# One layer of a graph network with experts: the plan and the splits of the experts' weights moved into the experts' stage, and four smaller moves of loads

## The chip, the cores and the metric

One Trainium2 chip, of which one core runs the whole program. The metric is the device time of one execution in microseconds. TensorE (PE in the rows), VectorE (DVE), ScalarE (ACT), GpSimd (POOL) and SyncE (SP) run their own instruction lists and meet through semaphores. SP and POOL issue the DMAs of this kernel.

## The reference, cut to what matters

```python
xn = layernorm(x)                                   # x: 6250 x 256, f32
h_all = einsum('ni,rio->nro', xn, weight)           # 20 relations
agg = segment_sum(h_all[src, rel] * norm, dst)      # 200000 edges, sorted by dst
x1 = x + relu(agg) + attention(xn) @ Wproj.T + bproj    # second-order kernel attention, 8 heads
H = gelu(layernorm(x1) @ W1 + b1)                   # 256 -> 1024, exact gelu
probs = softmax(H @ Wg + bg)                        # 8 experts
e = argmax(probs)                                   # one expert for each node
out = x1 + probs[e] * (H @ Wd[e] + bd[e])           # Wd: 8 x 1024 x 256
```

All in f32. For f32 accuracy TensorE gets each factor as a rounded high part (type fp32r, a copy on ACT) and a low part (raw minus high, a subtraction on DVE), and sums three products: high by high, high by low, low by high.

## The kernel before, in words

The 6250 nodes are 49 tiles of 128. The stages follow each other; each is a `block` in which every engine has its own code, and an engine that ends its part waits for the others before the next block.

1. `edges` loads the lists `dst`, `src`, `rel` and `norm` (on SP, in that order, then the 5 MB of `weight`), turns them to f32 on DVE and transposes them on TensorE into tables of windows, indices and norms. DVE begins when all lists have landed (14 transfers).
2. `relations` computes `h_all` for a tile in ten chunks of 512 columns (`CH`, six matmuls each) and stores it to `table`. Its preamble splits `weight` in ten pieces, `w_high` on ACT (L358) and `w_low` on DVE (L406). Then `split(1, 0)` makes the halves of the first tile's input `xT` (L352, L398), and only then can TensorE begin (L445). Five banks of PSUM hold chunks, so chunk 5 needs chunk 0 emptied (L307): ACT empties the even chunks, DVE the odd ones, both in `body`, behind the preamble. The transposes of the next tile (`turn`, L430) stand behind chunk 6.
3. Gathers of the edges' messages beside the attention (`moments`, `readout`), until 2770 us.
4. `gate` handles seven batches of seven tiles. `centre` adds the aggregate to `x1` (L1411, needs the x1 load of the batch, L1288) and centres it, ACT squares it (L1343), `normalise` scales it, SP stores the pair (normalised, x1) to `rows` (L1296), TensorE turns it and multiplies it by W1 (`inner`, L1515), ACT takes the gelu (L1382). Of batch b+1, the centring and normalising run beside the matmuls of batch b. In ACT's list the square of b+1 stands behind the seventh gelu of b, and what follows waits with it. SP's list is: W1, Wg, b1, bg, x1 of batch 0, bd, five slices of Wd, and then in turn a store and an x1 load. `keep.stage` holds W1 first and the five slices after it.
5. `plan` finds from the counts per expert which expert each of the 56 slots of 128 nodes has (`keep.which`) and where its list begins (`keep.offs`), splits the eight slices of Wd (ACT L1613, DVE L1621), three of which it loads first, and ends with a block boundary.
6. `experts` takes the slots in 14 rounds of four. For each slot SP reads an offset from `keep.offs` (L1690) and loads the list (L1691), POOL turns it to indices (L1702) and gathers 128 rows of 2 KB (L1705). TensorE turns the round's rows (L1788), computes eight chunks of the hidden layer (`hidden`, L1802), each followed two chunks later by the product with Wd (`project`, L1816). ACT does the gelu and the high half of each chunk (L1738, L1742), DVE the low half (L1772). TensorE picks the expert's columns of Wd by a register: at the head of each round it reads four numbers from `keep.which` with four `value_load`s (L1822). The next round's `turn` is in the middle of the current one, and its `split` at its end.

The order of the work is written out by hand everywhere.

## Time and profile before

| what | value |
|---|---|
| median of 3 runs | 3501.96 us (3498.52 to 3504.72) |
| the profiled execution | 3507.29 us, its span 3505.7 us |
| PE busy | 3147.3 us (90%) |
| DVE, ACT, POOL busy | 1899.2, 875.6, 1709.1 us |
| mean granted clock of PE | 0.935 of full speed |
| longest single idle time of PE | 55.7 us, before the experts' first transposes |

PE is busy for nine tenths of the span, and the slices of the page show where it is not: the first (4), and those from 2700 us on (5, 8, 9, 9, 3, 8). The stages that the change touches are these; the long middle part (relations after the first tile, gathers, attention) keeps its code.

### The profile page before, as it was taken

To read this page: it belongs to the slowest core of one execution; us is meant where nothing else is said; L and a number is where in the kernel's file an instruction comes from. 1 tells how busy PE (TensorE), PEld (TensorE's weight loads), DVE (VectorE), ACT (ScalarE), POOL (GpSimd) and SP (SyncE) were. 2 spreads that over 40 slices of the span, in tenths; PEclk is the share of its full clock that TensorE was granted. 3 is DMA by queue.
4 is the path that set the end of the run, shared out by engine and by line. 5 is a ranking of instruction groups with operands and counts; after the bars stand their busy time and mean duration, and the time that the engine had idled before them with its cause. 6 is when DMAs were issued, how large, how long until landed. Compare 5 with 4: busy or idle time off the path is not lost. (4 is left out here: it accounts for less than half of the span.)

```text
span 3505.7 us, 61393 instructions
## 1 busy us (share of the span) xinstructions
PE 3147.3 (90%) x20567; PEld 2650.6 (76%) x20567; DVE 1899.2 (54%) x4269; ACT 875.6 (25%) x1732; POOL 1709.1 (49%) x1868
## 2 busy tenths in 40 slices
PE   4999999969888888889999999999999589938998
PEld 3888888846555555589999999999999567727887
DVE  5444444448877777756555555555555344333433
ACT  2222222221101000012222222222222145434443
POOL 0000000027777777767777777777777302222332
PEclk8999999989999999969999999999999789869999
DMA  3444444443333333334434343434343432121221
GB/s 133 190 203 203 190 200 207 190 174 102 104 104 104 104 103 105 103 89 116 115 114 117 113 116 113 117 113 116 113 117 113 128 114 75 42 72 54 60 66 30
DMA packets 147302, 415.85 MB, mean 119 GB/s; under 512 B 41858, under 2 KB 75130, under 8 KB 140946
## 3 DMA queue, kind: packets, MB, share of 16 engines
q0 software_dynamic: 86432, 233.63, 23.3%
q1 hardware_dynamic: 60786, 181.17, 13.3%
q8 instruction: 44, 0.72, 0.1%
q14 instruction: 40, 0.33, 0.0%
HBM read 260.04 MB, written 155.57 MB: 119 GB/s over the span
## 5 line engine op out<-in xcount | busy, mean ns | idle before, releaser
L507 POOL DMA_INDIRECT k_ring<-table,k_idxT x1548 | 1477.1, 954 | 543.4 <-issue 461.5
L445 PE MATMUL r_acc<-r_w_high,r_xT 128*128 128x512 f32 x1960 | 537.6, 393 | 11.4 <-DVE r_xT L398 11.4
L551 PE MATMUL g_queries_sum<-g_queries_hot,k_ring 128*128 128x64 f32 x3920 | 487.7, 279 | 24.0 <-DMA k_ring<-table,k_idxT 18.7
L551 PEld LDWEIGHTS g_queries_sum<-g_queries_hot,k_ring 128*128 128x128 f32 x3920 | 472.4, 197 | 29.1 <-issue 22.9
L925 ACT COPY q_fT<-q_turned 128x512 f32<-128x512 f32 x441 | 255.2, 587 | 832.2 <-PE q_turned L1037 832.2
L445 PEld LDWEIGHTS r_acc<-r_w_high,r_xT 128*128 128x128 f32 x1960 | 365.3, 188 | 86.0 <-issue 11.7
L1049 PE MATMUL q_y<-k_mom,q_fT 128*128 128x66 f32 x3136 | 423.6, 280 | 0.0
L1049 PEld LDWEIGHTS q_y<-k_mom,q_fT 128*128 128x128 f32 x3136 | 397.7, 199 | 17.3 <-issue 17.3
L551 PEld LDWEIGHTS m_turn<-g_keys_hot,k_ring 128*128 128x128 f32 x2352 | 280.4, 195 | 106.5 <-DVE k_aggT L560 50.5
L551 PE MATMUL m_turn<-g_keys_hot,k_ring 128*128 128x64 f32 x2352 | 299.4, 282 | 55.7 <-DMA k_ring<-table,k_idxT 52.6
L318 POOL DMA_DIRECT2D r_x<-in_x_dram x48 | 26.1, 543 | 655.3 <-PE r_turned L430 617.6
L307 DVE COPY k_aggT<-r_acc 128x512 f32<-128x512 f32 x245 | 169.1, 690 | 321.2 <-PE r_acc L445 321.2
L445 PE MATMUL r_acc<-r_w_low,r_xT 128*128 128x512 f32 x980 | 303.4, 391 | 0.0
L307 ACT COPY k_aggT<-r_acc 128x512 f32<-128x512 f32 x245 | 143.9, 587 | 507.7 <-PE r_acc L445 507.7
L611 DVE TENSOR_TENSOR q_qq<-q_qd,q_beside 128x1024 f32<-128x1024 f32 x196 | 238.3, 1217 | 55.1 <-PE q_turned L1037 49.0
L611 DVE TENSOR_TENSOR m_kk<-m_kd,m_beside 128x1024 f32<-128x1024 f32 x196 | 238.6, 1217 | 50.3 <-PE m_acc L805 43.8
L1037 PE MATMUL q_turned<-k_ident,q_qq 128*128 128x128 f32 x1568 | 246.6, 289 | 5.7 <-DVE q_qq L611 5.3
L803 PE MATMUL m_acc<-m_kk,m_v 128*33 128x512 f32 (+1 forms) x784 | 230.1, 670 | 15.3 <-POOL k_momw L673 15.3
L1037 PEld LDWEIGHTS q_turned<-k_ident,q_qq 128*128 128x128 f32 x1568 | 203.7, 160 | 17.5 <-DVE q_qq L611 5.7
L445 PEld LDWEIGHTS r_acc<-r_w_low,r_xT 128*128 128x128 f32 x980 | 184.5, 188 | 39.4
L560 DVE TENSOR_TENSOR k_aggT<-k_aggT,g_queries_sum 128x128 f32 x245 | 69.9, 285 | 243.1 <-PE g_queries_sum L551 243.0
L1772 DVE TENSOR_TENSOR f_h_low<-f_hp,f_h_high 128x512 fp32r<-128x512 f32 x112 | 76.1, 689 | 210.8 <-ACT f_h_high L1742 210.8
(278 smaller groups left out, 4287.1 us busy)
## 6 DMA issues: line engine op xcount, KB each, us to landing
table<-k_aggT SPq DMA_DIRECT2D x48, 2560.0 KB, 7.5
k_ring<-table,k_idxT POOLq DMA_INDIRECT x1568
rows<-n_both SPq DMA_DIRECT2D x7, 1792.0 KB, 6.7
k_stage<-in_L_ffn_Wd_dram SPq DMA_DIRECT2D x8, 1024.0 KB, 7.1
x<-q_res SPq DMA_DIRECT2D x49, 128.0 KB
n_both<-x SPq DMA_DIRECT2D x7, 896.0 KB, 5.2
r_x<-in_x_dram POOLq DMA_DIRECT2D x48, 128.0 KB, 2.3
q_x<-in_x_dram SPq DMA_DIRECT2D x48, 128.0 KB
```

What stands on the lines that cost most here:

```text
L307: copy(rows[:, k, c * 512:(c + 1) * 512], acc[:, c % BANKS, :]).then_inc(emptied[c % 2], 1)
L318: pool.dma_start(xs[:, k, :], x[bass.ds((n - 1) * P, P), :]).then_inc(loaded[k], 16)
L445: last = nc.tensor.matmul(acc[:, c % BANKS, :], xT[:, k, a, kc, :], w[:, kc, c * RPC:(c + 1) * RPC, :].rearrange("p r o -> p (r o)"), star ...
L507: self.nc.gpsimd.indirect_dma_start(self.rows[:, slot, t, :], None, self.table, bass.IndirectOffsetOnAxis(ap=self.keep.idxT[:, col:col + 1 ...
L551: last = self.nc.tensor.matmul(self.sums[j][:, k * WIN:(k + 1) * WIN], self.rows[:, slot, t, k * P:(k + 1) * P], self.hot[:, j, t, :], sta ...
L560: self.nc.vector.tensor_tensor(self.keep.aggT[:, :, bass.ds(node, WIN)], self.keep.aggT[:, :, bass.ds(node, WIN)], self.sums[j].rearrange( ...
L611: nc.vector.tensor_tensor(out[:, hp * n:(hp + 1) * n].rearrange("p (h s d) -> p h s d", s=SHIFTS, d=D), plain, shifted, ALU.mult).then_inc ...
L803: last = nc.tensor.matmul(acc[p0:p0 + DV, hp, :], v1[0:m, h, :], kk[0:m, h * n:(h + 1) * n], start=first, stop=is_last(i), skip_group_chec ...
L925: nc.scalar.copy(fT[:, b % RING], turned[:, b % 2]).then_inc(copied, 1)
L1037: last = nc.tensor.transpose(turned[:, b % 2, n, :], a, keep.ident[:])
L1049: last = nc.tensor.matmul(y[:, hp * DV2:(hp + 1) * DV2], fT[:, b % RING, n, :], m, start=False, stop=(b == FCH - 1), skip_group_check=True)
L1772: nc.vector.tensor_tensor(h_low[:, m % H_RING, :], hp[:, m % 2, :], h_high[:, m % H_RING, :].bitcast(F32), ALU.subtract).then_inc(h_low_re ...
```

## The change

Five edits.

- `edges`: the tails of `dst` (`top`) are loaded behind `dst` and ahead of `src`; `dst` and `top` have a semaphore of their own, and DVE works on them first (minimum, maximum, window offsets) and computes `idx` from `src` and `rel` after that.
- `relations`: `split(1, 0)` stands behind the first of the ten pieces on ACT and on DVE.
- `gate`: SP loads x1 of batch 0 and W1 (into `w1_raw`, at the addresses of `w1_low`) at once, without the wait for POOL's constants. The slices of Wd go one by one behind the x1 load of each batch, `bd` in batch 5. `stage` is gone; a slice is loaded to where its low half will stand.
- `plan` is no longer a block. Its 18 small DVE operations open DVE's part of `experts` (their scratch is in row 0 of ring places 8 to 11 of `xs`), SP starts its lists when they are done (`planned`), the first five splits come behind them on DVE, and at once on ACT. The last three slices are loaded by SP ahead of the lists of slots 4, 8 and 12 and split in round 0 behind chunks 2, 3 and 4. TensorE waits in round 0 for each chunk's low half.
- TensorE reads the four experts of a round by one `load` into four registers.

```diff
 def edges:                       # SP
             sp.wait_ge(padded, 5)
-            for k in ("dst", "src", "rel"):
-                load(sp, raw[k], named[k])
-            tail(sp, top, dst)
-            load(sp, nrm, norm)
+            load(sp, raw["dst"], dst, dst_loaded)
+            tail(sp, top, dst, dst_loaded)
+            for k in ("src", "rel"):
+                load(sp, raw[k], named[k], loaded)
+            load(sp, nrm, norm, loaded)
...
-            v.wait_ge(loaded, 16 * 14)
+            v.wait_ge(dst_loaded, 16 * 5)
             step.mark(nc.vector.tensor_copy(dstf[:], raw["dst"][:]))
...
-            step.mark(nc.vector.tensor_scalar(idx[:], raw["src"][:], float(RELS), None, ALU.mult))
-            step.wait()
-            step.mark(nc.vector.tensor_tensor(idx[:], idx[:], raw["rel"][:], ALU.add))
...
             nc.vector.tensor_reduce(wide[:], span[:], AX_X, ALU.add).then_inc(ready, 1)
+            v.wait_ge(loaded, 16 * 9)
+            step(nc.vector.tensor_scalar(idx[:], raw["src"][:], float(RELS), None, ALU.mult))
+            nc.vector.tensor_tensor(idx[:], idx[:], raw["rel"][:], ALU.add).then_inc(ready, 1)
 def relations:                   # ACT; the same two lines on DVE
             for c in range(CH):
                 nc.scalar.copy(piece(w_high, c), piece(keep.weight, c)).then_inc(high_ready, 1)
-            split(1, 0)
+                if c == 0:
+                    split(1, 0)
 def gate:                        # SP
+            load_x1(0)
+            sp.dma_start(keep.w1_raw[:], W1.rearrange("(k p) h -> p k h", p=P)).then_inc(loaded, 16)
             sp.wait_ge(consts, n_consts)
-            for dst, a in ((keep.stage[:, 0]..., W1...),
-                           (wg[:, :, 0:EXP], Wg...),
+            for dst, a in ((wg[:, :, 0:EXP], Wg...),
...
             for b in range(batches):
-                after(sp, stored, 16 * b)
-                sp.dma_start(both[:, :, 1, :], x1[batch(b), :]...).then_inc(x1_loaded, 16)
-                if b == 0:
-                    sp.dma_start(keep.bd[:], bd...).then_inc(keep.wd_loaded, 16)
-                    sp.wait_ge(x_low_ready, 1)
-                    for c in range(STAGE):
-                        sp.dma_start(keep.stage[:, c]..., Wd[:, c * P:(c + 1) * P, :]...)
                 sp.wait_ge(xn_ready, b + 1)
                 sp.dma_start(rows_flat[batch(b), :]..., both[:]...).then_inc(stored, 16)
+                if b + 1 < batches:
+                    sp.wait_ge(stored, 16 * (b + 1))
+                    load_x1(b + 1)
+                if b < STAGE:
+                    sp.wait_ge(x1_loaded, 16 * (b + 2))
+                    sp.dma_start(keep.wd_raw[b]..., Wd[:, b * P:(b + 1) * P, :]...)
+                elif b == STAGE:
+                    sp.dma_start(keep.bd[:], bd...).then_inc(keep.wd_loaded, 16)
 def experts:                     # SP
+            sp.wait_ge(planned, 2)
             for t in range(SLOTS):
+                if t in (ROUND, 2 * ROUND, 3 * ROUND):
+                    c = STAGE + t // ROUND - 1
+                    sp.dma_start(keep.wd_raw[c]..., Wd[:, c * P:(c + 1) * P, :]...)
...                               # ACT
+            def high(c):
+                if c >= STAGE:
+                    act.wait_ge(keep.wd_loaded, 16 * (HC + 1))
+                nc.scalar.copy(keep.wd_high[:, c, :], keep.wd_raw[c]).then_inc(wd_high_ready, 1)
             act.wait_ge(keep.b1_ready, 1)
+            for c in range(STAGE):
+                high(c)
             split(0)
...                               # ACT and, with low, DVE: in the loop over chunks
+                if r == 0 and LAG <= c < LAG + HC - STAGE:
+                    high(STAGE + c - LAG)
...                               # DVE
+            plan()
+            for c in range(STAGE):
+                low(c)
+            v.wait_ge(planned, 2)
             split(0)
...                               # TensorE, in project
+                if r == 0:
+                    pe.wait_ge(wd_low_ready, c + 1)
...
+            def choose(r):
+                pe.load(expert_regs[r % 2], keep.which[0:1, r * ROUND:(r + 1) * ROUND])
+                return [pe.snap(expert_regs[r % 2][j], min_val=0, max_val=EXP - 1) for j in range(ROUND)]
             turn(0)
+            pe.wait_ge(planned, 2)
             for r in range(ROUNDS):
-                chosen = [pe.value_load(keep.which[0:1, r * ROUND + j:r * ROUND + j + 1], ...)
-                          for j in range(ROUND)]
+                chosen = choose(r)
```

PE at the head of round 1, before: `k_which` is the list of experts, `f_y` the sums of the previous round, `f_hp` the hidden layer of this one.

```order
L1816 MATMUL f_y<-k_wd_high,f_h_low 128x256
L1822 TENSOR_LOAD k_which
L1822 ISA x2
L1822 TENSOR_LOAD k_which
L1822 ISA x2
L1822 TENSOR_LOAD k_which
L1822 ISA x2
L1822 TENSOR_LOAD k_which
L1822 ISA x2
L1802 MATMUL f_hp<-f_x_high,k_w_high 128x512 x2
L1802 MATMUL f_hp<-f_x_high,k_w_low 128x512 x2
```

The same place after the change (round 0, whose rows are those of every round):

```order
L1792 MATMUL f_turned<-k_ident,f_xs 128x128 x8
L1829 TENSOR_LOAD k_which
L1830 ISA
L1806 MATMUL f_hp<-f_x_high,k_w_high 128x512 x2
L1806 MATMUL f_hp<-f_x_high,k_w_low 128x512 x2
L1806 MATMUL f_hp<-f_x_low,k_w_high 128x512 x2
```

Three of the four loads are gone from between the matmuls, and with them all but one of the rows that stand with them.

SP in the gate's stage, from its first DMA, before (`n_both` is the batch's x1 and normalised rows, `k_stage` W1 and then Wd, `x` the x1 in memory):

```order
L1284 DMA k_stage<-in_L_ffn_W_dram 128x2x1024
L1284 DMA n_wg<-in_L_ffn_Wg_dram 128x8x8
L1284 DMA n_b1r<-in_L_ffn_b_dram 8x128
L1284 DMA n_bg<-in_L_ffn_bg_dram 128x8
L1288 DMA n_both<-x 128x7x256
L1290 DMA k_bd<-in_L_ffn_bd_dram 128x2048
L1293 DMA k_stage<-in_L_ffn_Wd_dram 128x8x256 x5
L1296 DMA rows<-n_both 128x7x512
L1288 DMA n_both<-x 128x7x256
```

And after (`k_w_raw` is the new place of W1, `k_wd_raw_early` that of the five slices):

```order
L1286 DMA n_both<-x 128x7x256
L1288 DMA k_w_raw<-in_L_ffn_W_dram 128x2x1024
L1292 DMA n_wg<-in_L_ffn_Wg_dram 128x8x8
L1292 DMA n_b1r<-in_L_ffn_b_dram 8x128
L1292 DMA n_bg<-in_L_ffn_bg_dram 128x8
L1295 DMA rows<-n_both 128x7x512
L1286 DMA n_both<-x 128x7x256
L1303 DMA k_wd_raw_early<-in_L_ffn_Wd_dram 128x8x256
L1295 DMA rows<-n_both 128x7x512
```

x1 and W1 head the list, and nothing large stands any longer between the first x1 load and the first store.

DVE from the end of the plan to the first chunks of the experts, before (`c_o` are sums of the plan, `f_h_low` the low halves of the hidden layer):

```order
L1643 TENSOR_SCALAR k_which<-c_o 1x56
L1644 TENSOR_REDUCE c_o<-c_pgap 1x56
L1645 TENSOR_TENSOR c_o<-c_o,c_hundreds 1x56
L1646 TENSOR_SCALAR k_offs<-c_o 1x56
L1621 TENSOR_TENSOR k_wd_low<-k_stage,k_wd_high 128x2048 x5
L134 UNCONDITIONAL_BRANCH
L1746 UNCONDITIONAL_BRANCH
L1750 TENSOR_TENSOR f_x_low<-f_turned,f_x_high 128x1024
L1772 TENSOR_TENSOR f_h_low<-f_hp,f_h_high 128x512 x8
```

And after (the plan's scratch is now called `f_xs`):

```order
L1760 TENSOR_SCALAR k_which<-f_xs 1x56
L1761 TENSOR_REDUCE f_xs<-f_xs 1x56
L1762 TENSOR_TENSOR f_xs<-f_xs 1x56
L1763 TENSOR_SCALAR k_offs<-f_xs 1x56
L1732 TENSOR_TENSOR k_wd_low_early<-k_wd_raw_early,k_wd_high 128x2048 x5
L1711 TENSOR_TENSOR f_x_low<-f_turned,f_x_high 128x1024
L1774 TENSOR_TENSOR f_h_low<-f_hp,f_h_high 128x512 x3
L1732 TENSOR_TENSOR k_wd_low_late<-k_wd_raw_late,k_wd_high 128x2048
L1774 TENSOR_TENSOR f_h_low<-f_hp,f_h_high 128x512
L1732 TENSOR_TENSOR k_wd_low_late<-k_wd_raw_late,k_wd_high 128x2048
L1774 TENSOR_TENSOR f_h_low<-f_hp,f_h_high 128x512
```

The plan's end is now ahead of all slices on DVE, the two block boundaries are gone, and the last three slices stand between the chunks of round 0.

## Rows read from the trace of the kernel before

**Rows 1.** Busy time by stretch: us, each engine (x count), PEclk, DMA share, GB/s.
```profile
2805.60:2847.62 42.02, 31.17 (x148) 24.61 (x148) 14.18 (x15) 17.62 (x24) 0.00 (x0) 0.81 0.47 162
2847.62:2882.27 34.65, 33.86 (x198) 27.39 (x198) 16.56 (x27) 19.25 (x27) 0.00 (x0) 0.95 0.24 80
3124.45:3496.70 372.25, 338.92 (x2128) 300.17 (x2128) 139.90 (x230) 154.16 (x239) 111.06 (x153) 0.99 0.19 55
```

**Rows 2.** Timeline, edges stage, DVE: start us, us, instruction, [idle before <-releaser].
```profile
15.71 1.23 DVE L219 CAST k_xnT<-k_xnT 128x2048 f32<-128x2048 int32 x1 [15.56 <-DMA k_xnT<-in_edge_weight_dram]
...
20.65 2.28 DVE L225 TENSOR_REDUCE e_low<-k_xnT 128x4 f32<-128x2048 f32 x1
...
29.34 0.55 DVE L237 CAST k_base<-e_rows 1x392 int32<-1x392 f32 x1 [1.99 <-PE e_count L254]
```

**Rows 3.** Busy time by stretch, while the edge lists load (last column GB/s).
```profile
6.00:8.00 2.00, 0.00 (x0) 0.00 (x0) 0.00 (x0) 0.00 (x0) 0.00 (x0) 1.00 1.04 383
```

**Rows 4.** Timeline, first tile of the relations' stage.
```profile
49.78 11.44 DVE L406 TENSOR_TENSOR r_w_low<-k_aggT,r_w_high 128x1024 fp32r<-128x1024 f32 x10
...
61.98 1.19 PE L445 MATMUL r_acc<-r_w_high,r_xT 128*128 128x512 f32 x2 [11.37 <-DVE r_xT L398]
...
67.17 0.69 DVE L307 COPY k_aggT<-r_acc 128x512 f32<-128x512 f32 x1 [5.29 <-PE r_acc L445]
...
69.90 0.69 DVE L307 COPY k_aggT<-r_acc 128x512 f32<-128x512 f32 x1 [1.14 <-PE r_acc L445]
...
72.77 0.35 DVE L390 TENSOR_SCALAR r_x<-r_x,r_inv 128x256 f32<-128x256 f32 x1
```

**Rows 5.** Timeline, start of the gate's stage.
```profile
2782.14 1.90 ACT L1368 CAST k_w_high<-k_stage 128x2048 fp32r<-128x2048 f32 x1 [18.92 <-DMA n_bg<-in_L_ffn_bg_dram]
...
2784.37 2.02 DVE L1411 TENSOR_TENSOR n_both<-n_both,n_tp 128x1792 f32<-128x1792 f32 x1 [12.54 <-DMA n_both<-x]
...
2792.82 2.01 DVE L1419 TENSOR_REDUCE n_var<-n_both 128x7 f32<-128x1792 f32 x1
```

**Rows 6.** The seven x1 loads (L1288), issue to landing.
```profile
DMA to landing us min/median/max: 4.9/5.2/6.3
```

**Rows 7.** The seven stores of `rows` (L1296), issue to landing.
```profile
DMA to landing us min/median/max: 6.3/6.7/14.3
```

**Rows 8.** Timeline, the gate's batch 0.
```profile
2820.89 2.02 DVE L1411 TENSOR_TENSOR n_both<-n_both,n_tp 128x1792 f32<-128x1792 f32 x1 [14.44 <-DMA n_both<-x]
...
2829.53 1.11 PE L1515 MATMUL n_hp<-n_x_high,k_w_high 128*128 128x448 f32 x2 [7.61 <-ACT n_h L1382]
```

**Rows 9.** Timeline, from the gate to the first expert matmul.
```profile
3082.66 9.10 ACT L1613 CAST k_wd_high<-k_stage 128x2048 fp32r<-128x2048 f32 x5 [22.46 <-PEq L134]
...
3091.20 0.15 DVE L1626 TENSOR_TENSOR c_taken<-k_ends,k_start 1x8 f32<-1x8 f32 x1
...
3096.39 0.18 DVE L1646 TENSOR_SCALAR k_offs<-c_o 1x56 int32<-1x56 f32 x1
3096.49 11.08 DVE L1621 TENSOR_TENSOR k_wd_low<-k_stage,k_wd_high 128x2048 fp32r<-128x2048 f32 x5
...
3108.89 12.38 SPq L1691 DMA_DIRECT2D f_om<-order  x12
...
3124.45 1.97 PE L1788 MATMUL f_turned<-k_ident,f_xs 128*128 128x128 f32 x8 [55.74 <-DMA f_xs<-rows,f_node]
```

**Rows 10.** Waits of PE in the experts' stage: us in total, times, longest.
```profile
PE f_hp L1802 <- issue: 20.2, 13, 1.7
```

**Rows 11.** Register loads on PE's sequencer in 3469 to 3470.4: ns min/median/max, starts.
```profile
L1822 PEldq TENSOR_LOAD <-k_which x3: 296/296/306, 3469.1 to 3470.4; - x3
```

**Rows 12.** Chain of waits, end of the last but one round.
```profile
3470.24 1.50 issue
```

**Rows 13.** Load of five registers at once (L540, DVE's sequencer) in 2000 to 2030.
```profile
L540 DVEq TENSOR_LOAD <-k_base x2: 1184/1186/1187, 2003.7 to 2027.1; - x2
```

**Rows 14.** DMA issue to landing of the three late Wd slices (L1604).
```profile
DMA to landing us min/median/max: 5.0/5.8/6.6
```

More of the change, by code:

```diff
@@ L1367, in _ @@
             act.wait_ge(loaded, 64)
-            nc.scalar.copy(keep.w1_high[:], keep.stage[:, 0].rearrange("p (k h) -> p k h", k=KC)).then_inc(x_high_ready, 1)
+            nc.scalar.copy(keep.w1_high[:], keep.w1_raw[:]).then_inc(x_high_ready, 1)
             act.wait_ge(b1_turned, 1)
@@ L1656, with experts @@
 assert SLOTS % ROUND == 0
-def experts(nc, keep, rows, order, out):
+def experts(nc, keep, rows, order, Wd, out):
     with Scope(nc) as s:
```

160 lines of the change are left out of this document (77 added, 83 removed).

## The prediction

> **What bounds the kernel now.** I read the busy shares and the forty slices first, then the busy time by stretch, then the timeline of each place that the diff touches, and last the chain of waits with the groups of waits. TensorE is the bound: it is busy nine tenths of the span, and the chain of the experts' stage is nearly all TensorE. So a change pays only where TensorE stands idle, and there it pays in full, because the stages follow each other and an earlier start is carried to the end. Six such places lie in the diff: the edges' stage (TensorE has almost nothing to do), the first tile of the relations [rows 4], the start of the gate [rows 5], the gate's batch 0, 42.02 us where the next batch takes 34.65 [rows 1], the 55.7 us ahead of the experts [rows 9], and 13 pauses between the 14 rounds, 20.2 us in all [rows 10]. The rest of the kernel is not touched.
>
> **Edges first by destination.** DVE waits until 15.71 for all lists [rows 2]. While they load, 383 GB/s flow [rows 3]; a list of 0.79 MB then takes 2.1 us, and three lists fewer stand ahead of DVE: it starts 6.2 us earlier, at about 9.5. The order of SP's queue is kept, only the two small tails of `top` move up. The pair of operations for `idx` takes about 3.3 us (20.65 less 15.71, less the casts of 1.23 and of a quarter of that) and is moved, not removed. Before, DVE waited 1.99 us for TensorE's `rows` and `count` ahead of 29.34; now `idx` lies there and covers them. Sum 6.2 + 2.0 = **8.2 us**. The other lists have landed at 15.7 and DVE asks for them at about 17.7. Bounds: if `dst` lands only with the rest, the 2.0 alone; if the other two lists stood in its way at no point and the start is earlier still, 10. I take 8.2, by the measured rate. `weight` is behind all this on the same queue in both versions and keeps its time; ACT asks for it some 6 us after it, by my estimate, so it doesn't take over.
>
> **First tile behind piece 0.** A piece is 1.14 us on DVE (11.44 for ten) and TensorE starts 0.8 us after the last, at 61.98 [rows 4]. Now it can start at 49.78 + 1.14 + 0.8 = 51.7, 10.3 earlier. It doesn't keep that. Chunks take TensorE 1.37 us (two between the emptyings at 67.17 and 69.90), so the pieces stay ahead. But DVE empties chunk 1 only when its ten pieces are done, now at 62.0, and the second tile is centred and scaled behind that. From this emptying to the end of the scaling were 73.12 - 67.17 = 5.95, of which 1.14 was a wait for TensorE that is gone: 4.8. The scaling ends at 66.8 and not at 73.1, and the second tile's transposes, which stand in TensorE's list behind chunk 6, wait for it (a new wait of about 2 us). **6.3 us.** Bounds: 4 (TensorE at the low clock longer), 10.3 (no such wait).
>
> **Gate, x1 first.** DVE waits for x1 until 2784.37, 12.54 us after its last work [rows 5]. SP now issues that load when the block opens, near 2770.3; an x1 load takes 5.2 us [rows 6], and the transposes that it is added to end about then: the add starts at 2776. The add, the sum and the centring are three operations of 2.02 and a small one: 2782.3. ACT's square stands behind the 1.90 of `w1_high`, which waits for the small loads. These landed at 2782.1; they are issued behind x1 and W1 now, 0.4 us sooner and with less data in the way, and I put them at 2781: the square starts at 2783.1, not at 2790.7, and the reduction on 2792.82 moves to 2785.3. **7.5 us.** Bounds: 5 (x1 and W1 share the bandwidth and x1 lands 2 us later), 8.4.
>
> **Gate, batch 0.** Before, the first store of `rows` stood behind 5 MB of Wd and took up to 14.3 us where the others take 6.3 to 6.7 [rows 7]; the x1 load of batch 1 waited for it, and DVE stood 14.44 us until 2820.89 [rows 8]. ACT reached the square of batch 1 and held the gelus behind it, so TensorE stood 7.61 us and then ran for a while at the lower of its clocks (1.2 GHz; the batch's mean is 0.81 of full, the next one's 0.95 [rows 1]), which I price at 2.2 us by estimate. Without the five slices the store lands 6.7 us after it is issued, the load 5.2 later, and the square is ready when ACT comes to it. 7.6 + 2.2 less the 0.8 that TensorE waits at this place in other batches: **9.0 us**, 33.0 for the batch. It may be a little shorter than 34.65, since batch 0 has no selection or count of an earlier batch. The slices now follow one x1 load each; 1 MB needs 5.8 us [rows 14] of a gap of more than 20, so no store meets them. Bounds 7 to 10.3.
>
> **From the gate to the experts.** Before: five casts of 1.82 on ACT from 3082.66, three subtractions on DVE, the plan from 3091.20 to 3096.57 (5.4 us), five more subtractions of 2.2, two block boundaries, and the lists from 3108.89; TensorE starts at 3124.45 [rows 9]. Now the plan opens the block: from 3083.0 (POOL's small constant first) to 3088.4, the first list 0.7 later with its register, at 3089.1: 19.8 us earlier. The five subtractions end at 3099.5, under the gathers, and TensorE's first transposes come at 3104.7 if all else keeps its time. Something is put beside it, though. SP issues a list each 1.03 us (12.38 for 12) and three slices stand between them, at about 3093, 3098 and 3102; their data meets the gathers of round 0, and DVE's subtractions lie beside POOL's index casts. I take 1.5 us for this. In round 0, ACT has 1.4 + 1.8 us of work in three chunks and DVE 1.25 + 2.2 [rows 1, 9], against 3.3 for a chunk: 0.3 us more. The slices have landed by 3108.1 [rows 14], and ACT asks for them behind chunk 2, eight microseconds or more after the transposes (estimate). 19.8 - 1.8 = **18.0 us**. Bounds: 10 (below), 19.8.
>
> The Trainium skill, DMA: Bandwidth & Descriptors, section Queues, rings and completion order, says that a DMA's semaphore rises on an engine only after all earlier writes of that engine, in whichever queue. By that rule a gather's end also waits for the slices' parts on the same engines. The skill's GPSIMD Engine Reference, section Specifications, says that GpSimd shares its SBUF interfaces with VectorE and is held up by instructions with two SBUF inputs, which the subtractions are. Neither is in the sum; both would be a way to the rival "crowded entry" below. No row here shows them.
>
> **Four registers by one load.** TensorE's sequencer reads one number in 0.296 us, and with what follows each load the starts are 0.65 apart: 3469.1 to 3470.4 for three [rows 11]. Four take it to 3471.7, while TensorE has finished at 3470.24 and stands 1.50 us [rows 12]; 20.2 / 13 = 1.55 on average [rows 10]. DVE's load of five registers takes 1.186 us [rows 13]; with the 0.296 of one, four are 0.96 on a straight line. From 3469.1 that is 3470.1, before TensorE is done; I leave 0.15 us. 1.4 x 13 = **18.2 us**. The halves that the next chunk needs are ready about 0.8 us before, so nothing else is late there; the wait for the first low half stays. Bounds: 0 (each register costs as before) and 20.2.
>
> **Sum.** 8.2 + 6.3 + 7.5 + 9.0 + 18.0 + 18.2 = 67.2. From the profiled execution, 3507.3, that is 3440; its time lies 5.3 above the median of the runs, and the moves don't depend on that, so from 3501.96: **3435**.
>
> **Rivals.**
> - *The pause stays.* The four-register load costs what four loads cost. For it: DVE's row shows that time grows with the registers. Against it: the straight line gives 0.96 and not 2.6. 3435 + 18 = 3453.
> - *Crowded entry.* Each of the first four casts on POOL waits for a subtraction, up to 2.2 us, and the fourth gather for a slice. 4 x 2.2 + 1.5 = 10.3 instead of 1.5: 3444. For it: all are in the same 10 us. Against it: POOL's and DVE's work lies side by side in all the gathers before.
> - *Loads don't come by their order.* `dst` lands with the other lists (-6), x1 with W1 (-2.5): 3443. For it: the engines of the queues are shared. Against it: rates near 383 GB/s leave little to share.
> - *Slower.* With fewer pauses TensorE's granted clock falls in the experts' stage. The place is the 372 us with 339 busy at 0.99 [rows 1]. At 0.80, 339 x (0.99 / 0.80 - 1) = 80 us: 3515. It decides from a mean clock of about 0.83. Against it: the clock in the rows is low after pauses, not in dense stretches.
>
> **How the numbers follow.** Forecast 0.67, pause stays 0.10, crowded entry 0.12, loads' order 0.08, slower 0.02, other 0.01. The forecast's own range is 3425 to 3444; two rivals lie in or at it, and the pause's 3453 is kept in: 3424 to 3454. A difference under 0.2% (7 us) can't be told from none: faster 0.97, same 0.01, slower 0.02.
>
> **What would show it.** In the changed profile: base copy on DVE near 21; relations' first matmul near 52 and a new wait of 2 us ahead of the second tile's transposes; the gate's first add 8 us earlier than its stage's old place; batch 0 near 33 us without a wait of TensorE over 1 us; 23 us or so from the block's opening to the experts' first transposes; pauses between rounds near 0.15 us. If TensorE waits for ACT or DVE in round 0 for more than 2 us, or if the pauses are 1 us, the prediction is wrong there.

## The result, and the profile after

The changed kernel takes **3424.62 us** in the median of 4 runs (3420.09 to 3427.25), the kernel before 3500.24 on the same chip: a ratio of 0.9782, with a 95% interval of 0.9765 to 0.9799, or 75.6 us less. Two later comparisons gave 77.9 and 65.8 us less. Forecast were 3435 and 67.2 less: the measured median lies 0.4 us under the forecast's own range of 3425 to 3444, and 0.6 us above the lower end of the wide one. The profiled execution took 3425.74 us, with a span of 3424.1.

Each stage has one row at which it can be cut in both traces. The table gives the time between two such rows.

| stretch | before | after | gain | forecast |
|---|---|---|---|---|
| edges, to the relations' first reduction | 44.39 | 36.18 | 8.2 | 8.2 |
| from there to the load that follows the relations | 703.31 | 695.95 | 7.4 | 6.3 |
| moments and readout (untouched) | 2022.33 | 2016.37 | 6.0 | 0 |
| gate's opening to the low part of x | 33.33 | 24.57 | 8.8 | 7.5 |
| batch 0 (low part of x to low part of x) | 42.12 | 31.79 | 10.3 | 9.0 |
| later batches (only SP's loads changed) | 237.18 | 232.83 | 4.35 | 0 |
| experts' opening to first transposes | 41.79 | 29.24 | 12.55 | 18.0 |
| first transposes to the end | 381.25 | 357.17 | 24.1 | 18.2 |

The rows give 81.6 in all (the two spans differ by 81.6), the medians 75.6. The six stretches that the change touches give 71.3. The two others need an explanation of their own. In moments and readout no instruction was changed. In the later batches the change put SP's loads of the Wd slices beside the work, and left every other engine's work as it was. The experiments come back to both.

**Edges.** The timeline of DVE after, which answers to [rows 2]:

```profile
8.94 1.23 DVE L220 CAST k_xnT<-k_xnT 128x2048 f32<-128x2048 int32 x1 [8.79 <-DMA e_top<-in_dst_dram]
...
20.63 0.55 DVE L238 CAST k_base<-e_rows 1x392 int32<-1x392 f32 x1
...
36.18 0.42 DVE L383 TENSOR_REDUCE r_total<-r_x 128x1 f32<-128x256 f32 x1 [3.38 <-DMA r_x<-in_x_dram]
```

DVE starts at 8.94 and not at 15.71, released by the small tail of the destinations, and the base copy has lost its wait: it comes 8.7 us earlier. Of this 0.5 is lost again to longer waits for TensorE's transposes, before the first reduction, 8.2 earlier.

**Relations.** The timeline of TensorE after, against [rows 4]:

```profile
43.69 1.19 PE L450 MATMUL r_acc<-r_w_high,r_xT 128*128 128x512 f32 x2 [1.30 <-DVE r_xT L402]
...
54.84 0.70 PE L450 MATMUL r_acc<-r_w_high,r_xT 128*128 128x512 f32 x2 [0.92 <-DVE k_aggT L310]
...
58.18 0.44 PE L435 MATMUL r_turned<-k_ident,r_x 128*128 128x128 f32 x2 [1.71 <-DVE r_x L394]
```

The start is 18.3 earlier, 8.2 of it owed to the edges, and of the other 10.1 2.6 are given back in two waits for DVE: 0.92 for the emptying of chunk 1, and 1.71 for the second tile's scaling. Before, the same transposes came without a wait, 0.67 us behind the scaling's end at 73.12:

```profile
73.79 0.38 PE L430 MATMUL r_turned<-k_ident,r_x 128*128 128x128 f32 x2
```

From 73.79 to 58.18 are 15.6 us, the gain of both stretches together.

**Gate.** The timeline of DVE after, against [rows 5, 8]; the block opens at 2748.50:

```profile
2754.08 2.02 DVE L1420 TENSOR_TENSOR n_both<-n_both,n_tp 128x1792 f32<-128x1792 f32 x1 [3.79 <-DMA n_both<-x]
...
2762.54 2.01 DVE L1428 TENSOR_REDUCE n_var<-n_both 128x7 f32<-128x1792 f32 x1
...
2779.64 2.02 DVE L1420 TENSOR_TENSOR n_both<-n_both,n_tp 128x1792 f32<-128x1792 f32 x1 [3.47 <-PE n_tp L1507]
```

The add of batch 1 no longer waits for a DMA but for TensorE's transposes. The longest store of `rows`, 14.3 us in [rows 7], is gone (issue to landing of the seven stores after):

```profile
DMA to landing us min/median/max: 6.4/6.7/6.8
```

Busy time by stretch, batch 0 of the gate after, against the first row of [rows 1] (us, each engine with its count, granted clock, DMA share, GB/s):

```profile
2775.31:2807.00 31.69, 27.83 (x148) 22.02 (x148) 14.18 (x15) 17.41 (x24) 0.00 (x0) 0.96 0.44 150
```

The same 148 instructions keep TensorE 27.83 us where they kept it 31.17: the clock is 0.96 and not 0.81. Its longest wait within the batch is 0.4 us, where it was 7.61.

**Entry of the experts.** Timeline of all engines after, against [rows 9]; the block opens at 3037.69:

```profile
3037.69 9.10 ACT L1688 CAST k_wd_high<-k_wd_raw_early 128x2048 fp32r<-128x2048 f32 x5 [22.15 <-PEq L134]
...
3043.19 11.08 DVE L1732 TENSOR_TENSOR k_wd_low_early<-k_wd_raw_early,k_wd_high 128x2048 fp32r<-128x2048 f32 x5
3044.29 3.68 SPq L1641 DMA_DIRECT2D f_om<-order  x4
...
3049.49 4.84 POOL L1652 CAST f_node<-f_om 128x1 int32<-128x1 f32 x1 [11.62 <-DMA f_om<-order]
...
3055.16 1.01 POOL L1655 DMA_INDIRECT f_xs<-rows,f_node  x1 [0.83 <-POOL f_node L1652]
3056.18 0.20 POOL L1652 CAST f_node<-f_om 128x1 int32<-128x1 f32 x1
...
3061.09 0.96 POOL L1655 DMA_INDIRECT f_xs<-rows,f_node  x1 [0.79 <-POOL f_node L1652]
...
3066.93 1.97 PE L1792 MATMUL f_turned<-k_ident,f_xs 128*128 128x128 f32 x8 [42.50 <-DMA f_xs<-rows,f_node]
```

The first list goes out 6.6 us behind the opening, where 6.4 were forecast. Then one cast of 128 numbers on POOL takes 4.84 us, while the next takes 0.20, and it ends at 3054.33, within 0.1 us of DVE's last subtraction (3043.19 + 11.08 = 3054.27). And the fourth gather, issued at 3061.09, is awaited until 3066.93, 5.84 us.

**Rounds.** TensorE's waits from 3067 to the end (us in total, times, longest), against [rows 10], and its register loads, against [rows 11]:

```profile
PE f_turned L1792 <- DMA f_xs<-rows,f_node: 42.5, 1, 42.5
PE f_hp L1806 <- DVE f_h_low L1774: 10.2, 15, 0.8
PE f_hp L1806 <- DVE f_x_low L1711: 2.5, 1, 2.5
```

```profile
L1829 PEldq TENSOR_LOAD <-k_which x14: 328/336/348, 3066.9 to 3389.3; - x14
```

The line "issue" with its 20.2 us is gone as a whole. The load of four registers takes 0.336 us, and one such load stands in each of the 14 rounds. The wait of 2.5 us for DVE in round 0 was 2.5 us before the change too, so the late splits in that round did not bring it.

Where two rounds meet, TensorE's last product of one and first product of the next, before and then after:

```profile
3469.97 0.28 PE L1816 MATMUL f_y<-k_wd_high,f_h_low 128*128 x1
3471.75 0.70 PE L1802 MATMUL f_hp<-f_x_high,k_w_high 128*128 128x512 f32 x2 [1.50 <-issue]
```

```profile
3390.16 0.28 PE L1822 MATMUL f_y<-k_wd_high,f_h_low 128*128 x1
3390.28 0.62 PE L1806 MATMUL f_hp<-f_x_high,k_w_high 128*128 128x512 f32 x2
```

The record of a product is 0.28 us long, but the next one starts 0.12 us after it began. From start to start the meeting took 1.78 us and now takes 0.12. So it cost 1.66 us more here, and not only the 1.50 that stand idle between the two records.

### The profile page after: what moved, and what is told of

It reads as the page before. It is cut to its first block and busy times, and to the rows that moved or that the text cites. A ratio compares the mean times of both kernels' runs of the same rounds, so it can differ in the third digit from the quotient of the medians.

```text
span 3424.1 us, 61240 instructions
## 1 busy us (share of the span) xinstructions
PE 3139.2 (92%) x20567; PEld 2645.5 (77%) x20567; DVE 1898.7 (55%) x4269; ACT 875.3 (26%) x1732; POOL 1708.5 (50%) x1868
## 5 line engine op out<-in xcount | busy, mean ns | idle before, releaser
L556 PE MATMUL g_queries_sum<-g_queries_hot,k_ring 128*128 128x64 f32 x3920 | 483.2, 278 | 19.2 <-DMA k_ring<-table,k_idxT 15.8
L556 PEld LDWEIGHTS g_queries_sum<-g_queries_hot,k_ring 128*128 128x128 f32 x3920 | 467.8, 196 | 24.1 <-issue 16.5
```

The lines of the kernel that those rows point to most:

```text
L556: last = self.nc.tensor.matmul(self.sums[j][:, k * WIN:(k + 1) * WIN], self.rows[:, slot, t, k * P:(k + 1) * P], self.hot[:, j, t, :], sta ...
```

## The experiments

### One load of four registers, alone

```
-                chosen = [pe.value_load(keep.which[0:1, r * ROUND + j:...], ...) for j in range(ROUND)]
+                pe.load(expert_regs[r % 2], keep.which[0:1, r * ROUND:(r + 1) * ROUND])
+                chosen = [pe.snap(expert_regs[r % 2][j], ...) for j in range(ROUND)]
```

> The kernel before, with one edit of the change alone: TensorE's four slot registers of a round come by one load of four instead of four loads. Theory A (the prediction's sum): 1.4 us a round for 13 rounds, so 18 us less than the kernel before, about 0.9948 of its time. Theory B (the load of four costs hardly more than a load of one, as the profile of the changed kernel reads, 0.34 us): the whole pause of about 1.7 us goes in each round, and what lies beside it hides nothing, so 22 to 24 us less, 0.9935. Theory C (the pause belongs to something else of the change, the plan's new place for instance): no change, 1.000.

Measured: 3479.89 us (3479.67 to 3481.68) against 3503.48, a ratio of 0.9933 with an interval of 0.9917 to 0.9950: 23.6 us less, theory B. From the first transposes to the end 357.94 us instead of 381.25, 23.3 less, and no "issue" among the waits. So 23.3 of the 24.1 us from the first transposes on belong to the load, and not to the change's other parts.

### Two loads of two registers

```
+                for h in range(0, ROUND, 2):
+                    pe.load(expert_regs[r % 2][h:h + 2], keep.which[0:1, r * ROUND + h:r * ROUND + h + 2])
```

> The kernel before, with TensorE's four slot registers of a round by two loads of two. Theory A (each load instruction has its fixed price and matmuls that are queued already cover the first part, so the pause goes by the number of loads): the pause before a round's first matmul falls from 1.55 us to 0.4 to 0.8 us, the pitch of a round from 26.24 to 25.1 to 25.5 us. Theory B (half the loads already lie under the queued matmuls): no pause is left, pitch 24.4 us as with one load. Theory C (the price goes by the registers): the pause stays at 1.5 us.

Measured: 365.43 us from the first transposes to the end, 15.8 less than before, 1.2 for each of 13 rounds. TensorE's waits and its register loads in this kernel:

```profile
PE f_hp L1802 <- issue: 4.5, 13, 0.4
```

```profile
L1824 PEldq TENSOR_LOAD <-k_which x28: 532/536/552, 3124.0 to 3454.5; - x28
```

The pause falls from 1.55 to 4.5 / 13 = 0.35 us, a little below theory A's range; B and C fall. Why the loads take what they take is not shown: one register 0.296 us [rows 11], two 0.536, four 0.336. The time doesn't grow with the number on a straight line, or in order at all.

### GpSimd's casts ahead of two subtractions

```
             for c in range(STAGE):
+                if c == 3:
+                    v.wait_ge(node_ready, ROUND)
                 low(c)
```

> The changed kernel, with VectorE made to let GpSimd's casts of the order to whole numbers go ahead of its fourth and fifth subtraction of the Wd slices (a wait for the fourth gather's node numbers). Theory A (the first of the four casts stands until VectorE's row of 11 us subtractions ends, which cost about 4.6 us): the first cast takes about 0.2 us, the gathers come 4 to 5 us earlier, from the opening of the block to the first transposes 24.6 us instead of 29.2; if the last subtractions are then late for round 0's down product, part of that comes back there. Theory B (the cast's 4.84 us has another cause, such as its first use after the lists' landing): it still takes over 4 us, and the time is the same.

Measured: 27.08 us from the opening to the first transposes, 2.2 less than the changed kernel. Timeline of this kernel's entry (the block opens at 3045.69):

```profile
3057.50 0.42 POOL L1652 CAST f_node<-f_om 128x1 int32<-128x1 f32 x1 [11.64 <-DMA f_om<-order]
...
3063.94 4.49 DVE L1732 TENSOR_TENSOR k_wd_low_early<-k_wd_raw_early,k_wd_high 128x2048 fp32r<-128x2048 f32 x2 [6.07 <-POOL f_node L1652]
3064.69 2.37 POOL L1655 DMA_INDIRECT f_xs<-rows,f_node  x1 [0.79 <-POOL f_node L1652]
...
3067.06 1.42 POOL L1652 CAST f_node<-f_om 128x1 int32<-128x1 f32 x1
...
3072.77 1.97 PE L1794 MATMUL f_turned<-k_ident,f_xs 128*128 128x128 f32 x8 [41.84 <-DMA f_xs<-rows,f_node]
```

The first cast takes 0.42 us, and ends at 3057.92, where DVE's first three subtractions end at 3057.88: it was DVE's subtractions that held it, theory A. But only half of the 4.6 us came back. The wait let DVE go as soon as the fourth cast was done, and so the fourth gather, which TensorE needs, now met the subtractions: 2.37 us on POOL instead of 0.96, and the cast behind it took 1.42. The late subtractions cost nothing later (357.33 us from the first transposes to the end).

### The late slices ahead of the lists

```
+            for c in range(STAGE, HC):
+                sp.dma_start(keep.wd_raw[c]..., Wd[:, c * P:(c + 1) * P, :]...)
             sp.wait_ge(planned, 2)
             for t in range(SLOTS):
-                if t in (ROUND, 2 * ROUND, 3 * ROUND):
-                    ...
```

> The changed kernel, with the three late Wd slices issued at the opening of the experts' block, before the order's lists, instead of between the expert loads behind slots 4, 8 and 12. Theory A (the slices' transfer crowds the fourth gather, which lands 5.8 us after its issue where it took 3.4 before): the transposes come 2.5 us earlier and the fourth gather lands in about 3.4 us. Theory B (the gather's time comes from the sixteen expert loads issued then): no gain, or a loss, since the lists land later behind the slices, by up to 5 us.

Measured: 26.84 us, 2.4 less; timeline of the entry, which opens at 3029.78:

```profile
3043.11 3.30 POOL L1651 CAST f_node<-f_om 128x1 int32<-128x1 f32 x1 [13.15 <-DMA f_om<-order]
...
3053.18 0.96 POOL L1654 DMA_INDIRECT f_xs<-rows,f_node  x1 [0.79 <-POOL f_node L1651]
...
3056.62 1.97 PE L1791 MATMUL f_turned<-k_ident,f_xs 128*128 128x128 f32 x8 [41.54 <-DMA f_xs<-rows,f_node]
```

The fourth gather lands 3.44 us after its issue instead of 5.84: theory A. The list lands 1.5 us later behind the slices, but that cost nothing here, since the cast was held anyway, until 3046.41, when DVE's five subtractions (3035.28 + 11.08 = 3046.36) were done.

### Both, and the wait one slot later

```
+                if c == 3:
+                    v.wait_ge(node_ready, ROUND + 1)
```

with the slices first as above.

> The changed kernel with two edits of the experts' entry: the three late Wd slices are issued at the block's opening, ahead of the lists, and VectorE's fourth and fifth subtraction wait until GpSimd has issued the fourth gather (node numbers of the fifth slot). With the wait one slot earlier the fourth gather's own issue ran into VectorE's 4.49 us of subtractions and took 2.37 us instead of 0.96, the cast behind it 1.42 instead of 0.20, and the gather landed 8.1 us after its issue began. Theory A (the two causes are separate and add up: GpSimd stands while VectorE's long subtractions run, and the slices crowd the fourth gather): the lists land 13.3 us after the opening, four casts and gathers take 7.2 us, the fourth gather lands 3.4 us after its issue; from opening to the first transposes 24.0 us instead of 29.2, and the kernel 5 us less than the changed one. Theory B (one limit lies behind both, the gathers' data): the transposes do not come before 26.8 us.

Measured: 23.65 us from the opening to the first transposes, 5.6 less than the changed kernel: theory A. Timeline of the entry, which opens at 3050.18:

```profile
3063.39 0.18 POOL L1651 CAST f_node<-f_om 128x1 int32<-128x1 f32 x1 [13.03 <-DMA f_om<-order]
...
3070.34 0.96 POOL L1654 DMA_INDIRECT f_xs<-rows,f_node  x1 [0.79 <-POOL f_node L1651]
...
3073.83 1.54 PE L1793 MATMUL f_turned<-k_ident,f_xs 128*128 128x128 f32 x6 [38.56 <-DMA f_xs<-rows,f_node]
```

Every cast takes 0.2 us and the fourth gather lands in 3.49. The total, 3426.86 us (3417.84 to 3432.38), doesn't tell it from the changed kernel: its executions spread over 15 us, for a reason that lies elsewhere, as shown below.

### The early slices ahead of the first store, twice

```
+            for c in range(STAGE):
+                sp.dma_start(keep.wd_raw[c]..., Wd[:, c * P:(c + 1) * P, :]...)
             for b in range(batches):
                 sp.wait_ge(xn_ready, b + 1)
```

The issues of the slices behind the later x1 loads are left out in turn.

> The changed kernel, with all five early Wd slices issued in the gate's stage ahead of batch 0's store of rows, as before the change, while the x1 loads stay first. Theory A (batch 0 was 10.3 us shorter because the store and the x1 load of batch 1 no longer stand behind 5 slices' transfer): batch 0 takes 40 to 42 us again, the kernel 8 to 10 us more than the changed one. Theory B (the gain of batch 0 came from x1's order alone): batch 0 stays near 32 us.

Measured: batch 0 takes 32.80 us, as in theory B. But the slices were issued from 2758.88 to 2769.5 and the store at 2772.89; they had nearly passed when it came, and it landed in 9.8 us and not in 14.3. So the place was not the one of before, and the test did not decide. With one more line ahead of the loop it is:

```
+            sp.wait_ge(x_low_ready, 1)
```

> The changed kernel, with all five early Wd slices issued in the gate's stage at the place they had before: behind the wait for the low part of W1, some 8 us ahead of batch 0's store of rows. An earlier run had them 14 us ahead of the store, and batch 0 was only 0.6 us longer, the x1 load issued 9.8 us behind the store. Theory A (store and x1 load queue behind the slices' transfer, which made batch 0 10 us longer): with the slices' transfer under way when the store starts, the store takes 14 us and batch 0 40 to 42 us. Theory B (batch 0's length comes from elsewhere, such as x1 of the first batch): batch 0 stays at 32 to 33 us.

Measured: batch 0 takes 42.75 us, 42.12 before the change: theory A. The timeline of this kernel shows SP's issues and DVE's wait:

```profile
2763.17 8.54 SPq L1295 DMA_DIRECT2D k_wd_raw_early<-in_L_ffn_Wd_dram  x5
2771.76 2.92 SPq L1299 DMA_DIRECT2D rows<-n_both  x1
2786.08 0.37 SPq L1286 DMA_DIRECT2D n_both<-x  x1
```

```profile
2791.34 2.02 DVE L1420 TENSOR_TENSOR n_both<-n_both,n_tp 128x1792 f32<-128x1792 f32 x1 [14.65 <-DMA n_both<-x]
```

The store takes 14.3 us again [rows 7], its issue 2.92 us as in the kernel before, and DVE stands 14.65 us where it stood 14.44 [rows 8]. In both runs the later batches have no slice to load and take 237.9 and 237.3 us; with the slices the other profiles of the changed kernel and its variants have 237.0 to 239.0, but for the 232.83 of the first. So the slices cost nothing there that shows. The two runs together also show that there was slack: with a store landing 3.1 us later batch 0 stays within what the profiles without any such edit have, 31.8 to 33.0 us, and with one landing 7.6 later it takes 11 us more.

### The second tile's scaling among the splits

```
                 if c == 0:               # ACT
                     split(1, 0)
+                if c == 1:
+                    square(2, 1)
+                if c == 4:
+                    root(2)
...
             centre(1, 0, 1)          # DVE
+            centre(2, 1, 1)
             normalise(1, 0)
...
+                if c == 4:
+                    normalise(2, 1)
+                if c == 6:
+                    empty(v, nc.vector.tensor_copy, 1, 0, 1, 1)
```

> The changed kernel, with the second tile's centring and scaling in relations moved up among the first tile's splits of the weights, and the emptying of chunk 1 ahead of the last three splits on VectorE. Theory A (TensorE's two waits in the first tile, 0.92 us for the emptying of chunk 1 and 1.71 us at the second tile's transposes, come from VectorE doing this behind its splits): both go, relations' stage is 2 to 3 us shorter than 688.4 us. Theory B (VectorE's splits are then late by what is put among them, 2.2 us): the waits move to the last chunks' products and the stage stays at 688.4 us within 0.7.

Measured: from the relations' first product to the load behind the stage 687.71 us against 688.44, 0.7 less: hardly anything, theory B. TensorE's waits in the first 80 us:

```profile
PE r_turned L448 <- DVE r_x L400: 9.2, 1, 9.2
PE r_acc L463 <- ACT k_aggT L310: 2.1, 1, 2.1
PE r_acc L463 <- DVE r_xT L408: 1.3, 1, 1.3
```

Both waits for DVE are gone, and one of 2.1 us for ACT's emptying of a chunk has taken their place. Theory B had the effect right but not the place: it named DVE's splits, and it is ACT. The edit itself made ACT late, by the place it gave `root(2)`, as ACT's timeline shows:

```profile
48.65 0.20 ACT L350 ACTIVATE r_sd<-r_var 128x1 f32<-128x1 f32 x1 [2.18 <-DVE r_var L397]
```

ACT stands 2.18 us there with five casts and all emptyings still to come. So the run does not show that nothing can be gained here: with `root(2)` behind more of the casts the 2.1 us might go as well, which no run tried.

### The changed kernel again

> The changed kernel once more, nothing altered, to read how far one stage differs between executions. Theory A (the chain from relations' end to the gate's opening, 6 us shorter after the change, is code that the change does not touch, and differs from run to run with the granted clock, as the profiles of the changed kernel's variants do: 2002 to 2021 us): this profile again lands somewhere in 2000 to 2023 us for that stretch, and the stages that the change touches agree with the first profile within 1 us. Theory B (a part of the change shortens that stretch by the 6 us, by the state it leaves the clock in): it lies at 2016 us within 1 us.

Measured: 3426.38 us, from 3414.55 to 3435.17, in 4 executions. The profiled one has moments and readout at 1999.78 us, and the stretches that the change touches agree with the first profile (relations 688.40 and 688.44, gate's start 24.68 and 24.57 to the low part of x, batch 0 32.07 and 31.79, entry 29.21 and 29.24, from the first transposes to the end 357.37 and 357.17). The later batches take 238.02 us, where the first profile has 232.83 and all the others 237.0 to 239.0. So theory A: the same kernel gains 6.0 us in the middle in one profile and 22.6 in the other, and 4.35 or nothing in the later batches, and neither figure can be credited to the change. In the later batches TensorE's work is the same, and keeps it 208.3 us in the first profile and 212.3 in the second.

Where the middle differs can be read from one stretch, the opening of the readout. Busy time by stretch, of the changed kernel's first profile, then of its second:

```profile
1500.00:1550.00 50.00, 49.63 (x236) 47.03 (x237) 19.73 (x45) 7.50 (x15) 26.05 (x28) 0.54 0.27 77
```

```profile
1500.00:1550.00 50.00, 50.00 (x418) 47.45 (x417) 30.07 (x63) 12.96 (x26) 37.81 (x41) 0.98 0.39 111
```

TensorE is busy in both all the time, but does 236 products in one and 418 in the other: the granted clock is 0.54 and 0.98, so nearly the whole stretch lies at 1.2 GHz in the one and at 2.4 GHz in the other. The moments and the first tile's readout end 21 us apart (827.2 and 806.1 us behind the load). In the profile of the kernel before the stretch is low as well:

```profile
1515.00:1560.00 45.00, 42.99 (x195) 41.52 (x196) 17.95 (x36) 5.68 (x11) 27.48 (x29) 0.50 0.30 85
```

### Is it the seam?

Ahead of that stretch TensorE stands twice, for 5.3 and 2.2 us, in the chain of the readout's first tile. It does so in the changed kernel's second profile too. There the clock was 0.61 from 1490 to 1500, and back at 1.00 from 1510 on. So these pauses alone do not decide. To see whether they are needed, I filled the seam with products that nobody reads:

```
+                for _ in range(n):
+                    nc.tensor.transpose(both[:, 0:P], keep.ident[:], keep.ident[:])
```

> The changed kernel, with 54 transposes of the identity into a bank that nobody reads put on TensorE at the seam from moments to readout (8 ahead of the first projection, 36 behind it, 10 ahead of the second), where it stands for 5.3 and 2.2 us in the chain of the first tile. In the profiles so far the granted clock in the 40 to 50 us behind that seam is 0.50 in all executions but two, and the first seven tiles of the readout take 21 us more than in those two; the middle of the kernel is then 2016 to 2022 us, and else 2000. Theory A (the clock falls there because TensorE stands in the seam, and stays low for a stretch): with the seam filled the clock stays at 1.0 there in every execution, relations' end to the gate's opening takes 2000 us, and the times lie together at 3405 to 3418 us, 10 to 15 us under the changed kernel's median. Theory B (the low stretch comes from what TensorE does ahead of the seam or from elsewhere on the chip): the clock is still 0.50 there in most executions, the transposes cost 2 to 8 us at that clock, and the median is 3425 to 3435 us.

> The changed kernel with both: the filled seam, and the experts' entry as measured before at 23.65 us instead of 29.2 (the three late Wd slices first, VectorE's fourth and fifth subtraction behind the fourth gather). Theory A (both gains stand and add): 5.5 us less than the kernel with the filled seam alone, 3400 to 3412 us. Theory B (the seam brings nothing): 5.5 us less than the changed kernel at the same spread, 3409 to 3430 us.

> The changed kernel, unaltered, on the same chip as the two with the filled seam, for their comparison. Both theories: 3414 to 3435 us, median near 3425, in two groups some 18 us apart by whether the readout opens at a granted clock of 0.50 or 1.0.

All three ran on one chip. The filled seam: 3423.18 us in the median of 6, in two groups, three executions from 3414.79 to 3416.63 and three from 3429.73 to 3437.34. The changed kernel: 3432.09, from 3424.77 to 3436.43, in 5. The filled seam and the better entry: 3415.73, from 3403.85 to 3426.30, in 6. Busy time by stretch of the filled seam's profiled execution:

```profile
1490.00:1500.00 10.00, 6.26 (x54) 5.76 (x53) 8.94 (x20) 1.70 (x4) 7.56 (x9) 1.00 0.37 107
1500.00:1550.00 50.00, 50.00 (x248) 47.64 (x247) 20.37 (x43) 7.96 (x16) 26.08 (x28) 0.56 0.25 74
```

In the seam TensorE is now busy 6.26 of 10 us at full clock, and it falls all the same right behind it, under full work. Theory A, which wanted the clock at 1.0 in every execution, falls. Theory B in its strict form isn't shown either, as half of the executions lie low. The median of 3423.18 also lies under B's 3425 to 3435. The profile of the kernel with both edits has 1.00 in the same 50 us. What decides in one execution stays open. The changed kernel beside them did not show the two groups that were expected around 3425: its five lie within 12 us, around 3432. The kernel with both edits lies in the range that "the seam brings nothing" gave, but 16.4 us under the changed kernel where 5.5 were expected, so its total says little beside such a spread.

The kernel before has two groups too: of its 11 executions on this chip four lie from 3484.76 to 3487.76 and seven from 3497.46 to 3504.92. The mean granted clock, which is known for each execution, goes with the groups: 0.940 to 0.945 in the four and 0.934 to 0.939 in the seven, and for the filled seam 0.947 to 0.949 in the three low ones and 0.941 to 0.945 in the others. Where in an execution the clock was lower only the profiled ones show: of the eleven profiles of the changed kernel and its variants three have 0.98 to 1.00 in the 50 us and 1999.8 to 2001.8 us for moments and readout, and eight have 0.54 to 0.57 and 2016.4 to 2023.7. The changed kernel's own profiled execution of the first kind took 3414.55 us, its two of the second 3425.74 and 3436.43. So the spread is found with both kernels. That it is as frequent in both is not shown: on the three chips of the other experiments the kernel before stayed within 3501.80 to 3507.21 us in 21 executions, while the changed kernel took 3414.55 to 3435.17 in four on one of them.

The last kernel is the fastest seen: its ratio to the kernel before is 0.9772 (0.9743 to 0.9801), that of the changed kernel beside it 0.9808 (0.9782 to 0.9834). The intervals overlap. What is shown by its trace is the entry, 22.90 us against 29.29.

## Why the prediction was right, and where it was wrong

**Right in mechanism, and in the sum partly by luck:** the edges, 8.2 us for 8.2. DVE starts at 8.94, where 9.5 was said, which gives 0.6 more, and 0.5 is lost in the waits for TensorE's transposes. Over all profiles of the changed kernel and its variants the first reduction comes at 34.5 to 36.3 us, so that this profile's 8.2 is near the lower end. The forecast also put the new wait at the second tile's transposes: 1.71 us for 2. The 0.92 for chunk 1 was not named.

**Right in mechanism, too small in size, three times by about 1 us.** The relations gave 7.4 for 6.3. The sum took the gain from one end of the scaling to the other, but before the change the transposes stood 0.67 us behind that end; and the scaling ends at 58.12, where 66.8 - 8.2 = 58.6 was worked out, as DVE's wait for ACT's root in it is 0.27 us and was 0.87. (That the first product would stand near 52 left out the edges' own 8.2; it is at 43.69, which is 51.9 less 8.2.) The gate's start gave 8.8 for 7.5, because the small loads behind x1 landed 9.7 us after the opening and not 11; their issues on SP were shorter (0.48 us for `b1r`, 2.40 before). Batch 0 gave 10.3 for 9.0. The run with the slices at their old place confirms the mechanism as a whole; what was mis-sized is the part at the low clock, priced at 2.2 us, while TensorE's busy time fell by 31.17 - 27.83 = 3.3.

**Failed: the term of the load of four registers, 18.2 us.** Measured are 24.1, and 23.3 with the load alone, both above the term's bound of 20.2. Two things were wrong in it. The price was a straight line from one register (0.296) and five on another engine (1.186) to 0.96 for four; measured are 0.336, and 0.536 for two. But the sum had left only 0.15 us of pause a round, so this is worth 2 us at most. The larger part is that the term, and its bound with it, was read from the idle time between two records, 1.55 us a round. From start to start a pause cost 0.16 us more, since a record of 0.28 us is followed by the next after 0.12: 1.71 a round, 22.2 for 13. The first pair of products of a round was followed by the next after 0.54 us behind a pause and is now after 0.46, which adds 1.0. Together they give 23.2, against 23.3 measured with the load alone. The 0.8 from there to 24.1 stay open.

**Failed: the price of the crowded entry.** The sum had 1.5 us for it, and 7.25 were paid (19.8 - 12.55): 4.6 in one cast on POOL and 2.5 in the fourth gather, as the experiments showed one by one. The rival "crowded entry" had both causes and 10.3 us. Its reason against was that POOL's and DVE's work lay side by side in all gathers before. There POOL issues gathers and casts nothing, and DVE's two-operand instructions beside it take up to 1.5 us; those 1548 issues took 0.94 to 1.18 us. Here a cast met a row of five instructions of 2.2 us. Why an issue took 2.37 us beside two of these, and none did so in the middle part, is not shown. And it had the first cause in a form that didn't come, four casts held for 2.2 us each: one cast stood until the whole row was through, 4.84 us, and the other three took 0.2. By the Trainium skill's GPSIMD Engine Reference, section Specifications, GpSimd shares its SBUF interfaces with VectorE, whose instructions with two SBUF inputs contend for them; the trace of the entry agrees, with the cast that ends 0.06 us behind the last subtraction and takes 0.42 us when the subtractions stand elsewhere. The prediction had named that rule and given it nothing in the sum. By the Trainium skill's DMA: Bandwidth & Descriptors, section Queues, rings and completion order, a DMA's semaphore rises on an engine only after that engine's earlier writes, in whichever queue, and so a gather's would wait for the slices' parts ahead of it; the gather that lands in 3.44 us instead of 5.84 without them agrees with it, though mere sharing of bandwidth would look the same here.

**The sum.** The two failed terms go against each other (5.9 more, 5.45 less), and the three small ones add 3.7: the touched stretches gave 71.3 us for 67.2. The other 4.3 of the 75.6 lie in moments and readout and in the later batches. The forecast put these at nothing, and from one execution to the next they don't keep their length: 1999.8 to 2023.7 us for moments and readout over the profiles of the changed kernel and its variants, where three profiles of the kernel before and its variants have 2017.3 to 2022.3. From 3434.8, the forecast's sum, 4.2 go for the touched stretches, 4.3 for the untouched, and 1.7 because the kernel before came at 3500.24 in the comparison and not at 3501.96: that is 3424.6. That the total came no further off is luck in part, as one failed term covered the other.

Of the rivals, "the pause stays", "loads don't come by their order" and "slower" did not come: the clock from the first transposes on is 0.98 after and was 0.99 before.

## What to carry to other kernels

A pause of a microsecond between rounds is worth a look at the register loads: one load of four registers took 0.34 us where four loads, begun 0.65 us apart, took 2.6. What a pause costs is read from start to start of the products around it, and how long a load of another width takes is measured, not drawn on a line. When work is moved beside other work, put a price on each pair that now lies side by side: a small cast on GpSimd that the next four DMAs hang on should not fall under a row of VectorE's long two-operand instructions, and a bulk load should not go just ahead of the gather that ends the wait. And take stage lengths from several profiles before crediting a change with them: an untouched stage moved here by more than most of the edits brought.

## What the runs showed of the hardware

- A load of registers on TensorE's sequencer took 0.296 us for one, 0.536 for two and 0.336 for four.
- A cast of 128 numbers on GpSimd stood for all that was left of five back-to-back subtractions of VectorE (4.84 us, and 3.30 where it came later), and an indirect DMA's issue on GpSimd took 2.37 us instead of 0.96 under two of them.
- Behind the same code TensorE's clock was 0.54 of full in 50 us of one execution and 0.98 in another, in a stretch in which it was busy throughout; the middle of the kernel took 2016.4 to 2023.7 us in the profiles of the first kind and 1999.8 to 2001.8 in the others, and filling the pauses ahead of it did not end it.
